# Two edge sorts interleaved on VectorE, against the first sort alone with the second in its waits and behind its list

### What does this kernel compute?

```python
edge_index = jnp.stack([src, dst])
x = x + _L0_gnn_ref(_layernorm(x), edge_index, W, att_src, att_dst, bias)
x = x + _L0_ffn_ref(_layernorm(x)[None], ..., router_edge_index)[0]
x = x + _L1_gnn_ref(_layernorm(x), ..., edge_index)
x = x + _L1_ffn_ref(_layernorm(x)[None], ...)[0]
...
h = (x @ W).reshape(n, HEADS, C)                  # HEADS 4, C 64
a_src = jnp.einsum('nhc,hc->nh', h, att_src)
a_dst = jnp.einsum('nhc,hc->nh', h, att_dst)
logits = a_src[src] + a_dst[dst]
logits = jnp.where(logits >= 0, logits, NEG_SLOPE * logits)
ex = jnp.exp(logits - seg_max[dst])
alpha = ex / (segment_sum(ex, dst)[dst] + 1e-16)
out = segment_sum(alpha[:, :, None] * h[src], dst)
```

### Which lines change?

Three things. The first sort runs alone on VectorE; of the second sort, the keys and the first 36 merges are put into places where the first sort waits for a turn, and the rest, with turns of its own (own semaphores, PSUM bank 7; the first has bank 6), comes behind the first list. Seven of the twenty pieces of the tables stand between the second sort's turns, the other thirteen behind the second list as before. The virtual rows are summed tile by tile, as each group of five tiles is ready, and no longer head by head behind the last table.

```diff
+
+
+
...
                 for a in range(W // 128):
-                    last = mm(bank[6 + n % 2][:, a * 128:(a + 1) * 128], of[:, a * 128:(a + 1) * 128], by, start=True, stop=True)
+                    last = mm(bank[6][:, a * 128:(a + 1) * 128], of[:, a * 128:(a + 1) * 128], by, start=True, stop=True)
                 last.then_inc(turned, 1)
+
+            def turn2(n, of, W, by):
+
+                pe.wait_ge(asked2, n)
+                for a in range(W // 128):
+                    last = mm(bank[7][:, a * 128:(a + 1) * 128], of[:, a * 128:(a + 1) * 128], by, start=True, stop=True)
+                last.then_inc(turned2, 1)
 
             def top_columns(n):
 
                 pe.wait_ge(asked, n)
                 for k, t in enumerate(of):
...
-                turn(n + 2, sort1["a"], W1, turns[q - 1])
+                turn(2 * q - 1, sort1["a"], W1, turns[q - 1])
                 if q == 4:
                     top_columns(0)
-                turn(n + 3, sort1["ta"], W1, ident[:, :])
-                n += 3
-                if q < 7:
-                    turn(n + 1, sort2["a"], W2, turns[q])
-                    n += 1
-                if q == 1:
-                    first_tiles(16, 20)
-                if q == 2:
-                    first_tiles(20, 25)
+                turn(2 * q, sort1["ta"], W1, ident[:, :])
+                if q <= 2:
+                    first_tiles(13 + 4 * q, 17 + 4 * q)
                 if q == 4:
                     top_rows(0)
                 if q == 5:
                     pe.wait_ge(rows_in, 1)
                     pe.transpose(bank[3][0:HEADS * T, 0:P], product[0][:, 0:2, :, :].rearrange("p t h c -> p (t h c)")[:, 0:HEADS * T], ident[0:P, 0:P]).then_inc(rows_mm, 1)
+            n = 14
             s = sort1
             edges_of(n + 1, s, W1)
             over_all(n + 2, bank[5][:, 0:128], scr128[0])
             pe.wait_ge(asked, n + 5)
             mm(bank[4][0:32, 64:65], scr128[0][:, 0:32], ones[:, 0:1], start=True, stop=True)
             over_all(n + 5, bank[4][:, 0:32], scr128[0][:, 0:32])
+            turn2(1, sort2["a"], W2, turns[0])
             over_all(n + 6, bank[2][:, 0:32], scr128[1][:, 0:32])
             pe.wait_ge(asked, n + 7)
             pe.transpose(bank[5][0:1, 0:128], largest[:, 0:1], ident[:, :]).then_inc(turned, 1)
             n += 7
+            turn2(2, sort2["ta"], W2, ident[:, :])
+            for q in range(2, 8):
+                turn2(2 * q - 1, sort2["a"], W2, turns[q - 1])
+                turn2(2 * q, sort2["ta"], W2, ident[:, :])
 
 
             s = sort2
...
-            pe.wait_ge(v_rdy, 1)
-            for h in range(HEADS + 1):
-                for t in range(T):
-                    if h < HEADS:
-                        last = mm(bank[h][0:32, 0:260], onehot1[0:P, t, :], V[0:P, t, h, :], start=t == 0, stop=t == T - 1)
-                    else:
-                        last = mm(bank[h][0:32, 0:HEADS], onehot1[0:P, t, :].bitcast(FP32), below_s[0:P, t, :], start=t == 0, stop=t == T - 1)
-                last.then_inc(virt_mm, 1)
+            for t in range(T):
+                if t % J == 0:
+                    pe.wait_ge(v_part, t // J + 1)
+                for h in range(HEADS):
+                    last = mm(bank[h][0:32, 0:260], onehot1[0:P, t, :], V[0:P, t, h, :], start=t == 0, stop=t == T - 1)
+                    if t == T - 1:
+                        last.then_inc(virt_mm, 1)
+                last = mm(bank[7][0:32, 0:HEADS], onehot1[0:P, t, :].bitcast(FP32), below_s[0:P, t, :], start=t == 0, stop=t == T - 1)
+            last.then_inc(virt_mm, 1)
...
             def convert(r, i):
...
-            requests = served = 0
...
             def wanted(s, ins):
 
-                nonlocal requests
-                requests += 1
-                ins.then_inc(asked, 1)
-                s["mark"], s["request"] = None, requests
+                ins.then_inc(s["asked"], 1)
+                s["mark"], s["request"] = None, s["request"] + 1
 
             def turned_to(s, W):
 
-                dve.wait_ge(turned, s["request"])
-                return bank[6 + s["request"] % 2][:, 0:W]
+                dve.wait_ge(s["turned"], s["request"])
+                return bank[s["home"]][:, 0:W]
...
+
+            def placed(s, W, idx, val, rows):
+
                 answered()
-                placed(s, W, idx, val, rows)
-
-            def placed(s, W, idx, val, rows):
-
                 dve.wait_ge(consts, 17)
                 a = W // 128
-                cell, number = (bank[6 + k][:, 0:W].rearrange("p (a r) -> p a r", r=128)[:, :, 0:rows] for k in range(2))
+                cell, number = (bank[6 - k][:, 0:W].rearrange("p (a r) -> p a r", r=128)[:, :, 0:rows] for k in range(2))
...
             dve.wait_ge(ld_edges, 96)
             keys_of(sort1, e_src, e_dst, C1, sort1["b"][:, 0:C1])
             step(dve.memset(sort1["b"][:, C1:W1], PAD))
-            dve.wait_ge(ld_edges2, 32)
-            keys_of(sort2, e_src2, e_dst2, W2, sort2["a"])
-            for s, at in ((sort1, "b"), (sort2, "a")):
-                s["at"], s["mark"] = at, None
+            sort1["at"], sort1["mark"], sort1["request"], sort1["asked"], sort1["turned"], sort1["home"] = "b", None, 0, asked, turned, 6
+            sort2["at"], sort2["mark"], sort2["request"], sort2["asked"], sort2["turned"], sort2["home"] = "a", None, 0, asked2, turned2, 7
+
+            def merges(a, b):
+
+                for n in range(a, b):
+                    k, j = MERGES[n]
+                    if j == k - 1:
+                        flip(sort2, W2, 8, k)
+                    first_rows(sort2, j, n + 1 == len(MERGES))
+
             for k in range(1, 9):
                 if k == 8:
                     signs()
                 flip(sort1, W1, 9, k)
-                flip(sort2, W2, 8, k)
                 for j in range(k - 1, -1, -1):
                     first_rows(sort1, j)
-                    first_rows(sort2, j, k == 8 and j == 0)
             flip(sort1, W1, 9, 9)
 
 
+            done = 0
             for q in range(1, 8):
                 beside(q, 0)
+                if q == 2:
+                    dve.wait_ge(ld_edges2, 32)
+                    keys_of(sort2, e_src2, e_dst2, W2, sort2["a"])
                 for i in range(9):
-                    if 2 <= i < 2 + q:
-                        columns(sort2, W2, q, i - 2)
                     if q == 1:
                         first_rows(sort1, 8 - i, i == 8)
                     else:
                         rows(sort1, W1, 9, q - 1, i)
+                more = (0, 0, 3, 3, 0, 3, 2, 3)[q]
+                merges(done, done + more)
+                done += more
                 beside(q, 1)
-                late = min(3, 8 - q)
-                for i in range(8):
-                    if late <= i < late + q:
-                        columns(sort1, W1, q, i - late)
-                    rows(sort2, W2, 8, q, i)
+                for i in range(q):
+                    columns(sort1, W1, q, i)
+                more = (0, 0, 3, 2, 3, 2, 3, 3)[q]
+                merges(done, done + more)
+                done += more
             for i in range(9):
                 rows(sort1, W1, 9, 7, i)
-            served = requests
+            step.need(sort1["mark"])
             counted(sort1, W1, sort1["pos"], None, group1[:, :], scr128, idx1[:, :, :], val1[:, :, :], ROWS1, needed1[:, :], const[:, 4:5])
+            merges(done, done + 3)
+            placed(sort1, W1, idx1[:, :, :], val1[:, :, :], ROWS1)
             dve.sem_inc(lists_rdy, 1)
+            merges(done + 3, len(MERGES))
 
 
             s = sort1
             ts(columns_f[:, :], s["pos"][0:32, 0:CW], const[0:32, 9:10], None, ALU.add)
             ask(ts(scr128[1][:, 0:32], group1[:, :], s["carry"][:, 1:2], None, ALU.mult))
             ask(dve.tensor_reduce(largest[:, 0:1], f, AX, ALU.max))
+            columns(sort2, W2, 1, 0)
             step(dve.tensor_reduce(extra[:, :], onehot1[0:P].bitcast(FP32), AX, ALU.add))
             step(ts(extra[:, :], extra[:, :], float(CAP), None, ALU.mult))
             step(ts(pos2, s["pos"][:, 0:W2], const[:, 8:9], None, ALU.add))
             step(dve.tensor_reduce(flag[0:1, 0:1], bank[5][0:1, 0:128], AX, ALU.max))
 
 
+            dve.wait_ge(z_cells1, 16 * NZ1)
+            dve.wait_ge(z_row, 16)
+
+            def product_of(u):
+
+                g, k = u // 2, u % 2
+                tiles = slice(g * J, g * J + J)
+                tt(product[k], hb[:, tiles], cast([P, J, HEADS, 65], heads(2 + k)[:, tiles], 3), ALU.mult).then_inc(prod_rdy, 1)
+
+            def remainder(u):
+
+                g, k = u // 2, u % 2
+                tiles = slice(g * J, g * J + J)
+                dve.wait_ge(prod_rdy, u + 1)
+                dve.wait_ge(hi_rdy, u + 1)
+                step(tt(V[0:P, tiles, :, 130 * k + 65:130 * k + 130], product[k], V[0:P, tiles, :, 130 * k:130 * k + 65].bitcast(FP32), ALU.subtract))
+                if k:
```

(84 more changed lines are left out.)

### Where does the old version spend its time?

One profiled execution on the slowest core, in us unless ns is written; L12 is line 12 of the kernel. 1 busy time (PEld: TensorE's weight loads), 2 busy tenths in 40 slices (PEclk: granted clock), 3 DMA queues, 4 the chain that ended last, 5 costly groups with the idle time before them and its releaser, 6 DMA issues.

```text
span 2613.9 us, 35345 instructions
## 1 busy us (share of the span) xinstructions
PE 2212.2 (85%) x11583; PEld 1708.0 (65%) x11583; DVE 1500.0 (57%) x3256; ACT 1170.4 (45%) x2677; POOL 831.8 (32%) x760
## 2 busy tenths in 40 slices
PE   3521287898998979999999978998998999989997
PEld 2421276887887865444445645886886887878886
DVE  8888576887897955777775572222122224643322
ACT  4300243454444445767775334664664663422221
POOL 2002777777775767774000042000000001300000
PEclk9655688998999869999999989999999999989999
DMA  8940122212212254768763331441442343000001
GB/s 301 346 143 1 20 66 58 65 42 72 68 29 74 44 142 125 191 180 202 202 162 82 95 114 42 123 117 59 129 122 67 117 117 96 1 1 1 0 0 49
DMA packets 270435, 252.37 MB, mean 97 GB/s; under 512 B 128252, under 2 KB 250095, under 8 KB 269530
## 3 DMA queue, kind: packets, MB, share of 16 engines
q1 hardware_dynamic: 247565, 246.36, 32.3%
q0 software_dynamic: 21504, 0.22, 0.6%
q10 hardware_dynamic: 1242, 4.25, 0.6%
HBM read 169.52 MB, written 83.72 MB: 97 GB/s over the span
## 4 chain that ended last, share of the span: by engine, by line
PE 60%; DVE 4%; ACT 2%; issue 1%; DMA 0%; POOL 0%; SPq 0%; DVEq 0%; ACTq 0%
PE bank L1244 17%; PE bank L1108 7%; PE bank L1101 7%; PE bank L1333 7%; PE bank L1323 6%; PE bank L1230 3%; PE bank L1271 2%; PE bank L1156 2%; PE bank L1162 2%; PE bank L1039 1%; PE bank L1158 1%; PE bank L1202 1%; DVE am L2208 1%; PE bank L1026 1%; PE bank L1281 1%
## 5 line engine op out<-in xcount | busy, mean ns | idle before, releaser
L836 POOL DMA_INDIRECT cells<-val,idx x672 | 740.4, 1102 | 438.1 <-DVEq L2117 202.2
L2208 DVE SCALAR_TENSOR_TENSOR am<-row,below_s,RA 128x500 fp32r<-128x500 f32 (+1 forms) x700 | 435.7, 674 | 53.8 <-PE bank L1039 53.3
L1039 PE MATMUL bank<-V,am 128*125 128x260 f32 x2500 | 389.2, 297 | 64.5 <-DVE am L2208 63.6
L1692 ACT ACTIVATE turn<-piece 128x458 fp32r<-128x458 f16 x525 | 306.8, 587 | 213.7 <-PE bank L1244 190.1
L1244 PE MATMUL bank<-turn,Z_hi 125*128 125x458 f32 x1050 | 395.7, 377 | 5.8 <-issue 5.8
L1039 PEld LDWEIGHTS bank<-V,am 128*125 128x125 f32 x2500 | 333.6, 191 | 99.8 <-DVE am L2208 94.3
L1244 PE MATMUL bank<-turn,Z_lo 125*128 125x458 f32 x1050 | 390.7, 372 | 0.0
L1604 ACT ACTIVATE side<-row,plus_s 128x500 f16<-128x500 f32 (+1 forms) x448 | 257.9, 656 | 5.8 <-DVE am L2405 5.7
L885 POOL TENSOR_TENSOR XT_lo<-xT_s,XT_hi 128x250 fp32r<-128x250 f32 x25 | 17.0, 681 | 663.3 <-ACT xT_s L1720 663.3
L2686 DVE SCALAR_TENSOR_TENSOR RA<-bank,gates,RA 125x256 f32 (+1 forms) x200 | 96.7, 483 | 228.1 <-PE bank L1333 212.5
L2573 DVE TENSOR_TENSOR scaled<-bank,RD 128x458 f32<-128x458 f32 x42 | 24.7, 629 | 350.1 <-PE bank L1244 350.1
(11 more groups left out here) (446 smaller groups left out, 3017.0 us busy)
## 6 DMA issues: line engine op xcount, KB each, us to landing
piece<-cells_t SPq DMA_DIRECT2D x105, 572.5 KB, 3.8
cells<-VR SPq DMA_DIRECT2D x25, 896.0 KB, 16.8
cells<-zeros SPq DMA_DIRECT2D x25, 896.0 KB, 31.2
cells_t<-strip SPq DMA_DIRECT2D x50, 400.0 KB, 4.5
RA<-cells SPq DMA_DIRECT2D x30, 625.0 KB
ring<-cells SPq DMA_DIRECT2D x30, 625.0 KB
cells<-val,idx POOLq DMA_INDIRECT x672
y_d<-ystage SPq DMA_DIRECT2D x38, 224.0 KB
```

The lines of the kernel that those rows point to most:

```text
L836: pool.indirect_dma_start(out=cells, out_offset=bass.IndirectOffsetOnAxis(ap=at, axis=0), in_=number, in_offset=None).then_inc(done, 16)
L1039: last = mm(bank[4 + d][0:P, 0:260], am[:, k % NY, d * P:(d + 1) * P], V[:, s, m % HEADS, :], start=i == 0, stop=i == T - 1)
L1692: fn(turn32[:, t % KQ, :], piece[t // KQ][:, t % KQ, :], ACT.Copy).then_inc(t32_rdy, 1)
L2208: stt(am[:, y % NY, 0:n], row1[:, m % 3, 0:n], below_s[:, s, h:h + 1], slot_of(c, s)[:, 0:n], ALU.is_ge, ALU.mult).then_inc(am_rdy, 1)
```

### What were the times without the change?

| | |
|---|---|
| time, median of 3 runs | 2617.53 us (2616.66 to 2619.04) |
| the profiled execution's own time | 2615.66 us |
| its span | 2613.9 us |
| TensorE busy | 2212.2 us (85%) |
| VectorE busy | 1500.0 us (57%) |
| ScalarE busy | 1170.4 us (45%) |
| GpSimd busy | 831.8 us (32%) |
| TensorE on the chain of work that ended last | 60% |

### What happened to the run time?

Run time went down by 1.2%.

The changed kernel takes 2583.53 us (median, 2582.7 to 2590.23) where the kernel before took 2617.70 us beside it: a ratio of 0.9875, with a 95% interval of 0.9858 to 0.9892, some 34 us less. The profiled execution has a span of 2580.9 us, 33.0 us less than before.

What follows compares the result with a forecast made beforehand. VectorE was taken to bound up to 297 us, then GpSimd's scatter the first attention. List 22 us earlier (60 less 16 and 20 to 24), attention's end about 21 us earlier, TensorE-bound rest shifting: 2597 us, range 2583 to 2612.

Steps and rivals of the forecast that it cites:

- the list starts 22 us earlier: Start of the first list, at 237.8 us before: claimed to come about 22 us earlier with the second sort out of VectorE's way.
- an estimated 60 us of the second sort: VectorE ahead of the first list: second sort's merges, about 48 us, with keys, flips and copies an estimated 60 us, taken away.
- gave back 16 us: First sort alone on VectorE: pairs estimated 0.12 us dearer over some 135 pairs, 16 us given back.
- 20 to 24 us for the turns: First sort on VectorE: 14 turns of 2.1 us and their latency, filled by merges and keys, give back 20 to 24 us.
- not 48: Second sort on VectorE: 36 first merges and 84 later ones at 0.40 us a pair interleaved, about 48 us.
- The tables were put at 330 us: Tables ahead of the first attention: expected to end near 330 us instead of 296.5, the lone second sort costing more.
- the attention was put at 350 us: Start of the first attention: expected near 350 us instead of 337, about 13 us late.
- its end was put 21 us earlier: End of the first attention: expected about 21 us earlier, as later chunk waits can absorb the late start and earlier list.
- The virtual rows were to shrink to a fifth of 14.6 us: Virtual rows, 14.6 us of matmul behind the last table: claimed to shrink to about a fifth.
- VectorE's waits for the later chunks would swallow the later start and the earlier list both: Later chunk borders of the first attention: VectorE's waits of 40.8 us can absorb 13 plus 22 us.
- what lies behind the attention would shift with it: Work after the first attention, bound by TensorE: claimed to shift with the attention's end, about 21 us earlier.

### Why was the prediction right in direction and too small in size?

**The cause.** The kernel is faster because the list of cells and counts made from the first sort (the first list) is ready 34.7 us earlier (203.1 instead of 237.8 us). GpSimd scatters its entries from then on, and the first attention's chunks of target nodes went at the pace of that scatter: the loads of the chunks stood 83.6 us behind it before and 20.3 us after. With only the signal for that scatter moved back to 237 us, all else of the change in place, the kernel took 2621.6 us beside 2620.2 us for the kernel before, and VectorE's waits for cells behind the first chunk went from 7.3 back to 36.8 us. That run settles the main cause.

**What else it needs.** As these runs show it, the attention ends at about the later of two times: its start plus some 548 us of its own work (with no wait for a later chunk left it took 547.9 us in one run and 553.5 us in another), and the pace of the scatter. Before, only the second counted, so summing the virtual rows by tile in the kernel before, which had them summed 12 us earlier, gave 2618.0 us beside 2620.2 us, a ratio of 0.9993 whose interval holds 1. The change moves the second time down by over 30 us and the first one up. Attention tables made between the turns (the transposes of a sort by TensorE) and virtual rows summed by tile keep the first low: with the order of the sorts alone the attention started at 363.5 instead of 342.6 us, and the kernel took 2611.4 us, a ratio of 0.9967 against 0.9875 for the whole change. Part of that loss, a wait of 8.0 us in the attention and some 5 us behind it, has no cause that was found. With only the virtual rows by head again, the rest of the change in place, the attention started at 354.1 us and ended 2.8 us later. The parts do not add up: nothing measurable for the virtual rows alone, 0.3% for the order alone, 1.25% for all together.

**The step that was mis-sized: the list starts 22 us earlier; it was 34.7 us.** The prediction took an estimated 60 us of the second sort off VectorE's way to the list and gave back 16 us, because the first sort's pairs of min and max cost more alone, and 20 to 24 us for the turns, filled with work of the second sort. Both terms that were given back were too large. The 16 us charged 0.12 us to some 135 pairs, as if all had been interleaved. By the loops of the kernel before, the first sort has 136 pairs, and 44 of them already stood alone (of the nine steps along the rows only as many had a partner as the second sort had steps across them); 92 times 0.12 is 11 us. By the starts of the instructions in the two traces, the 136 pairs took 99.1 us before and 109.8 us after. The turns were the larger miss: before, VectorE already lost 9.8 us waiting for turns, for which the sum gave no credit. Afterwards it lost 4.0 us in the first sort, because merges of the second sort fill the rest. The waits in the kernel before, then in the changed one (us in total, times, longest):

```profile
DVE VR L1860 <- PE bank L907: 9.8, 8, 2.1
```

```profile
DVE VR L1872 <- PE bank L914: 4.0, 8, 1.1
```

Of the 36 merges that the second sort makes ahead of its first turn, 33 stand ahead of the first list, and they took 16.6 us there, so the turns cost 16.6 + 4.0 - 9.8 = 10.8 us. (The second sort's keys are made ahead of the list in both kernels.) The second sort's 120 pairs took 52.4 us before and not 48, as 28 of them stood alone too, and its copies out of PSUM 4.4 us. The sum with what was measured is 52.4 + 4.4 - 10.7 - 10.8 = 35.3 us, near the 34.7. In the changed kernel a turn looks like this on VectorE (start us, us; the last column is the idle time before):

```profile
110.84 0.43 DVE L1874 TENSOR_TENSOR VR<-VR 128x256 f32<-128x256 f32 x1
...
111.64 0.42 DVE L1874 TENSOR_TENSOR VR<-VR 128x256 f32<-128x256 f32 x1
...
112.31 0.28 DVE L1874 TENSOR_TENSOR VR<-VR 128x128 f32<-128x128 f32 x1
...
112.84 0.29 DVE L1874 TENSOR_TENSOR VR<-VR 128x128 f32<-128x128 f32 x1
...
113.37 0.29 DVE L1874 TENSOR_TENSOR VR<-VR 128x128 f32<-128x128 f32 x1
...
114.57 0.42 DVE L1872 COPY VR<-bank 128x256 f32<-128x256 f32 x1 [0.27 <-PE bank L914]
```

The first sort's last pairs go every 0.80 us, three merges of the second sort go every 0.53 us while TensorE turns, and the copy out of PSUM finds 0.27 us of idle time.

**What followed from that step.** The tables were put at 330 us and ended at 318.1, the attention was put at 350 us and began at 342.6, its end was put 21 us earlier and came 30.6 us earlier: by their size and direction these look like the 12.7 us of the list, passed on in full or in part, which no run took apart. The virtual rows were to shrink to a fifth of 14.6 us, about 3 us; the last of them ended 5.3 us behind the last table, so the shrinking was overrated, at no price that shows, as a start 11.5 us later moved the attention's end by 2.8 us.

**What was right.** That VectorE's waits for the later chunks would swallow the later start and the earlier list both: 40.8 us of them were there, and 7.3 us are left. That what lies behind the attention would shift with it: 30.7 us at the fill of RD, 30.6 us at the last layer's first matmul. The measured 2583.5 us lies inside the range of 2583 to 2612 us by half a microsecond, and that is luck: the gain was put at 20.5 us and was 34.

**A page and the trace.** The Trainium skill, "VectorE: DVE Perf Modes", section "The DRAIN you can't avoid", says that chains of VectorE instructions run no faster with fewer semaphores in between: eight copies took the same time with a wait behind each and with one at the end. This case's trace differs from that measurement: a pair of the first sort takes 0.80 us in the changed kernel, where the next pair has to wait for it, and 0.67 us in the kernel before (144.63 to 145.30 us), where an independent pair of the other sort followed. In that faster pair an instruction of 0.41 us was followed by the next after 0.33 to 0.34 us. The measurement decides: to take the second sort out has a price, and the sum was right to hold one.

### What carries over to other kernels?

Where a stage is fed piece by piece by a slow engine, read the waits of the queue that feeds it: if it waits for the feeder at every piece, the start of the feeder sets the end of the stage, and the start of the stage itself may even come later. Work that only a later stage needs should then leave the feeder's way and fill its waits. But the slack that this opens is used up by the first thing that puts the stage's own start off, so the two have to be sized together.

### What did the runs show of the hardware?

GpSimd's indirect DMAs, each of one column of 128 entries, set the pace of the first attention in the kernel before. Between 300 and 320 us there, where VectorE is idle, one starts every 1.26 us:

```profile
300.10 0.96 POOL L836 DMA_INDIRECT cells<-val,idx  x1 [0.30 <-issue]
301.36 0.96 POOL L836 DMA_INDIRECT cells<-val,idx  x1 [0.30 <-issue]
302.63 0.96 POOL L836 DMA_INDIRECT cells<-val,idx  x1 [0.30 <-issue]
```

With the order of the sorts alone, a row load of 250 KB took 16.5 us to land, where 3.4 us is the median of such loads in the kernel before. In that stretch, 780 to 810 us, the DMA engines were busy at 63% and moved 53 GB/s, the scatter stood 18.4 us and VectorE waited 8.0 us. The cause stays open.
